# Empty edge slots that name different nodes, and expert rows added into the output by accumulating scatters

### What does this kernel compute?

```python
# x: (3125, 256) f32, 50000 edges src/dst with 18 attributes, 16 heads
h = layernorm(x); qkv = h @ Wqkv + bqkv
qe = q[src] * SCALE + edge_attr @ Wq_rpe + bq_rpe
ke = k[dst] + edge_attr @ Wk_rpe + bk_rpe
attn = segment_softmax(sum_over_head_dim(qe * ke), src)
x = x + segment_sum(v[dst] * attn, src)

xn = layernorm(x) * gamma + beta
top_vals, top_idx = top_k(xn @ Wr + br, 2)          # 8 experts
w = softmax(top_vals)
for e in range(8):
    y += (gelu(xn @ W1[e] + b1[e]) @ W2[e] + b2[e]) * w_full[..., e]
return x + y
```

### What was edited?

A padding record names node p * 12 + j for its partition p and place j of a block of 12, so 1,536 different nodes, instead of node 0. The residual sum x is stored to the output during routing. The gates are computed per chunk during routing and travel with the routed rows (260 instead of 258 values). A tile's results are multiplied by the gate on VectorE and added into the output by a scatter that accumulates in the transfer; indices beyond the last node are dropped. The scatter of tile t waits until that of t - 2 has landed, and also for t - 1 where the expert changes. The results table, its loads, the combining and the stores behind it are gone.

```diff
@@ padding records @@
+            nc.gpsimd.iota(padrec[:, :, F_T:F_T + 1].bitcast(I32), [[1, PADG], [0, 1]], base=0,
+                           channel_multiplier=PADG).then_inc(S["pad_ready"], 1)
@@ sync: x and its attention are stored into the output while the rows are routed @@
+            for c in range(NCH):
+                sp.wait_ge(S["prep"], c * PREP + 2)
...
+                sp.dma_start(out[first * P:(first + blocks) * P, :].rearrange("(b p) d -> p b d", p=P),
+                             xs[:, first:first + blocks, :]).then_inc(S["out_begun"], 16)
+            sp.dma_start(out[(NB - 1) * P:N, :], xs[0:TAIL, NB - 1, :]).then_inc(S["out_begun"], 16)
@@ sync: the end @@
             for k in range(TR):
                 sp.wait_ge(S[f"stored{k}"], 16 * (NT // TR))
-            for c in range(NCH):
-                ge(sp, S["combined"], TOP * CB * (c - 1))
-                sp.dma_start(yg[c % 2][:, :, :], results_of[:, c * CB:(c + 1) * CB, :]).then_inc(S[f"yg_ready{c % 2}"], 16)
-            for c in range(NCH):
-                sp.wait_ge(S["combined"], TOP * CB * (c + 1))
-                first = c * CB
-                blocks = CB if c + 1 < NCH else CB - 1
-                sp.dma_start(out[first * P:(first + blocks) * P, :].rearrange("(b p) d -> p b d", p=P),
-                             xs[:, first:first + blocks, :]).then_inc(S["out_done"], 16)
-            sp.dma_start(out[(NB - 1) * P:N, :], xs[0:TAIL, NB - 1, :]).then_inc(S["out_done"], 16)
-            sp.wait_ge(S["out_done"], 16 * (NCH + 1))
@@ gpsimd: one scatter per tile of 128 routed rows @@
+            pool.wait_ge(S["out_begun"], 16 * (NCH + 1))
+            pool.wait_ge(S["needs"], 3)
             for t in range(NT):
+                need = 16 * ((t - 1) // TR + 1)
+                if t > TR:
+                    need = pool.value_load(needs_i[0:1, t:t + 1], min_val=16, max_val=16 * (NT // TR))
                 pool.wait_ge(S["y_copied"], t + 1)
-                nc.gpsimd.indirect_dma_start(results_dram, bass.IndirectOffsetOnAxis(dest[:, t:t + 1], 0),
-                                             yt[t % TR][:, :], None).then_inc(S[f"stored{t % TR}"], 16)
+                if t:
+                    pool.wait_ge(S[f"stored{(t - 1) % TR}"], need)
+                if t >= 2:
+                    pool.wait_ge(S[f"stored{(t - 2) % TR}"], 16 * ((t - 2) // TR + 1))
+                nc.gpsimd.indirect_dma_start(out, bass.IndirectOffsetOnAxis(dest[:, t:t + 1], 0), yt[t % TR][:, :], None,
+                                             bounds_check=N - 1, oob_is_err=False, compute_op=ALU.add).then_inc(S[f"stored{t % TR}"], 16)
@@ vector: gates per chunk, inside the chunk's slot computation @@
+                dve.wait_ge(S["gate_exp"], 2 * c + 2)
+                did(V.tensor_scalar(g_sum[:, :], g_exp[:, :], 1.0, None, ALU.add))
+                settle()
+                did(V.reciprocal(g_first[:, :], g_sum[:, :]))
+                settle()
+                did(V.tensor_tensor(g_second[:, :], g_first[:, :], g_exp[:, :], ALU.mult))
+                settle()
+                did(V.tensor_copy(hn[:, bass.ds(c * CB, CB), R_W1:R_W1 + 1], g_second[:, :].unsqueeze(2)))
+                did(V.tensor_tensor(hn[:, bass.ds(c * CB, CB), R_DW:R_DW + 1], g_first[:, :].unsqueeze(2), g_second[:, :].unsqueeze(2), ALU.subtract))
                 settle()
                 V.tensor_copy(slot[:, bass.ds(c * CC, CC)], slotf[:, :]).then_inc(S["slot_ready"], 1)
@@ vector: a tile's result, and its combining @@
-                V.tensor_tensor(yt[k][:, :], bank[5 + k][:, 0:DIM], b2s[:, bass.ds(ex * DIM, DIM)], ALU.add).then_inc(S["y_copied"], 1)
+                V.tensor_scalar(yt[k][:, :], ysum[k][:, :], gate[k][:, 0:1], None, ALU.mult).then_inc(S["y_copied"], 1)
...
-            for c in range(NCH):
-                dve.wait_ge(S[f"yg_ready{c % 2}"], 16 * (c // 2 + 1))
-                for q in range(CB):
-                    b = c * CB + q
-                    V.scalar_tensor_tensor(xs[:, b, :], yg[c % 2][:, q, 0:DIM], w0[:, b:b + 1], xs[:, b, :], ALU.mult, ALU.add)\
-                        .then_inc(S["combined"], 1)
-                for q in range(CB):
-                    b = c * CB + q
-                    dve.wait_ge(S["combined"], TOP * CB * c + q + 1)
-                    V.scalar_tensor_tensor(xs[:, b, :], yg[c % 2][:, q, DIM:TOP * DIM], w1[:, b:b + 1], xs[:, b, :], ALU.mult, ALU.add)\
-                        .then_inc(S["combined"], 1)
@@ scalar: gates of the chunk before, between two steps of a chunk @@
+            def gates(c):
+                act.wait_ge(S["router"], c * ROUTER + 2 * CB + 4)
+                ge(act, S["slots"], c * SLOTS)
+                A.activation(g_exp[:, :], behind[:, :], ACT.Exp).then_inc(S["gate_exp"], 1)
+
+                A.activation(warm[:, :], ones[:, 0:1], ACT.Sqrt).then_inc(S["gate_exp"], 1)
+
             roots(0)
             normed_turned(0)
-            with act.Fori(1, NCH) as c:
+            for c in range(1, NCH):
                 roots(c)
+                gates(c - 1)
                 normed_turned(c)
```

More of the change, by code:

```diff
@@ L100, in gnn_ffn @@
     PADG = 12
-    assert (NSLOT // P) % PADG == 0 and STK % 2 == 0 and STK <= P
+    assert P * PADG <= N and (NSLOT // P) % PADG == 0 and STK % 2 == 0 and STK <= P
     TOP = 2
@@ L109, in gnn_ffn @@
     TR = 3
-    RWD = DIM + 2
-    R_TOK, R_FIRST = DIM, DIM + 1
+    RWD = DIM + 4
+    R_TOK, R_FIRST, R_W1, R_DW = range(DIM, DIM + 4)
     REGION = NB * P + P
     NULL = NX * REGION
-    DUMP = TOP * NB * P
     CC = CB * TOP
@@ L125, in gnn_ffn @@
     routed_dram = nc.dram_tensor("routed_rows", (NULL + P, RWD), F32, kind="Internal").ap()
-    results_dram = nc.dram_tensor("expert_results", (DUMP + TOP * NT, DIM), F32, kind="Internal").ap()
-    results_of = results_dram[0:DUMP, :].rearrange("(b p n) d -> p b (n d)", p=P, n=TOP)
     rec_groups = rec_dram[LEAD:LEAD + NSLOT, :].rearrange("(g p j) r -> g p (j r)", p=P, j=G)
@@ L271, in gnn_ffn @@
         acc = sb("acc", [P, NB * AW])
-        w0 = sb("w0", [P, NB])
-        w1 = sb("w1", [P, NB])
         slot = sb("slot", [P, NC], I32)
         texp = sb("texp", [P, NT])
+        again = sb("again", [1, NT])
+        needs = sb("needs", [1, NT])
+        needs_i = sb("needs_i", [1, NT], I32)
         texp_i = sb("texp_i", [1, NT], I32)
@@ L278, in gnn_ffn @@
         fill_i = sb("fill_i", [1, NX], I32)
-        dest_sum = [sb(f"dest_sum{n}", [P, 1]) for n in range(TR)]
-        spare = sb("spare", [P, NT])
+        round_no = sb("round_no", [1, NT])
+        more = [sb(f"more{n}", [P, 1]) for n in range(TR)]
+        gate = [sb(f"gate{n}", [P, 1]) for n in range(TR)]
         dest = sb("dest", [P, NT], I32)
@@ L296, in gnn_ffn @@
         topi = sb("topi", [P, CB, 8], U32)
-        tops = sb("tops", [P, NB, TOP])
+        behind = sb("behind", [P, CB])
+        g_exp = sb("g_exp", [P, CB])
+        g_sum = sb("g_sum", [P, CB])
+        g_first = sb("g_first", [P, CB])
+        g_second = sb("g_second", [P, CB])
+        warm = sb("warm", [P, 1])
         topf = sb("topf", [P, CC])
-        e1 = sb("e1", [P, NB])
         hit = sb("hit", [P, NX, CC])
@@ L325, in gnn_ffn @@
         hidT = [sb(f"hidT{n}", [P, HID]) for n in range(TR)]
+        ysum = [sb(f"ysum{n}", [P, DIM]) for n in range(TR)]
         yt = [sb(f"yt{n}", [P, DIM]) for n in range(TR)]
-        yg = [acc[:, n * CC * DIM:(n + 1) * CC * DIM].rearrange("p (q d) -> p q d", q=CB) for n in range(2)]
         ffn.close()
@@ L341, in gnn_ffn @@
             mend_exp mend_summed mend_done init_ready ex_w ex_small rowc token_no den prep prep_act
-            norm_ready hnT_done xnT_ready logit_done router hit_ready counted slots slot_ready route route_act filled
-            zrows_ready sent0 xt_ready0 xt_ready1 xt_ready2 tx_done xt_copied dest_summed dest_ready h_done h_summed
-            gelu_done th_done hT_copied y_done y_copied stored0 stored1 stored2 yg_ready0 yg_ready1 combined out_done
+            norm_ready hnT_done xnT_ready logit_done router hit_ready counted slots slot_ready route gate_exp filled
+            zrows_ready sent0 xt_ready0 xt_ready1 xt_ready2 tx_done xt_copied more_ready gate_ready dest_ready h_done h_summed
+            gelu_done th_done hT_copied y_done y_copied stored0 stored1 stored2 out_begun needs y_summed out_done
             acc_in0 acc_in1 acc_in2 acc_in3 acc_in4 rows_begun""".split()
         S = {n: sem(n) for n in names}
-        SLOTS, ROUTE = 7, 18
+        SLOTS, ROUTE = 12, 18
         WINDOWS, MEND = 10, 7
@@ L425, in _ @@
                 sp.dma_start(wraw[r + NA:r + AUG, DH:2 * DH], bk_rpe.rearrange("(a n) -> a n", a=1)).then_inc(S["in_small"], 16)
-            sp.wait_ge(S["pad_ready"], 3)
+            sp.wait_ge(S["pad_ready"], 4)
             for f in range(NSLOT // P // PADG):
@@ L508, in _ @@
             sp.dma_start(routed_dram[NULL:NULL + P, :], zrows[:, :]).then_inc(S["filled"], 16)
+            for c in range(NCH):
```

(39 more changed lines are left out.)

### Where does the old version spend its time?

The page is one execution under the profiler, slowest core; times in us unless marked ns, Lnnn a source line. Parts: engine busy times, 40 slices in busy tenths (PEclk is TensorE's granted clock), DMA queues, the critical chain, the costliest instruction groups (busy, mean ns, idle before and its releaser), DMA issues.

```text
span 1750.8 us, 36328 instructions
## 1 busy us (share of the span) xinstructions
PE 1340.6 (77%) x8040; PEld 1020.3 (58%) x8041; DVE 1052.8 (60%) x3549; ACT 666.8 (38%) x2278; POOL 984.8 (56%) x1031
## 2 busy tenths in 40 slices
PE   5847787777777738998999999986762439999990
PEld 5736666666666526776777777764552426666660
DVE  6566666666666637776877777774453624444444
ACT  4412232222222225565666666663332312232220
POOL 1057777777777767777777777774420651212120
PEclk9956656556566669999999999998895559999995
DMA  9921111111111158998888888889954231111116
GB/s 249 390 93 39 38 37 39 39 39 37 39 38 40 43 155 264 275 278 261 259 261 259 255 257 256 253 242 158 166 112 164 79 112 49 60 54 57 57 45 229
DMA packets 186766, 252.93 MB, mean 144 GB/s; under 512 B 65654, under 2 KB 148348, under 8 KB 186328
## 3 DMA queue, kind: packets, MB, share of 16 engines
q0 software_dynamic: 49552, 139.31, 29.0%
q1 hardware_dynamic: 137160, 113.09, 21.0%
HBM read 177.61 MB, written 74.66 MB: 144 GB/s over the span
## 4 chain that ended last, share of the span: by engine, by line
PE 29%; POOL 18%; DMA 18%; issue 13%; DVE 9%; SPq 8%; ACT 3%; DVEq 0%; ACTq 0%; POOLq 0%
POOL sorted_edges L603 12%; DMA node_sums<-sums 7%; PE bank L1668 7%; POOL kv L618 6%; PE bank L1684 6%; PE bank L1575 5%; DMA kv<-kv_table,rec 4%; DMA sorted_edges<-recb,pos 3%; SPq L429 3%; DVE same L786 2%; PE bank L1553 2%; PE bank L1550 2%; PE bank L1547 2%; PE bank L1676 1%; DMA acc<-expert_results 1%
## 5 line engine op out<-in xcount | busy, mean ns | idle before, releaser
L618 POOL DMA_INDIRECT kv<-kv_table,rec x492 | 467.3, 950 | 194.0 <-issue 132.6
L603 POOL DMA_INDIRECT sorted_edges<-recb,pos x392 | 398.9, 1018 | 217.4 <-issue 115.6
L1575 PE MATMUL bank<-wv,ohw 128*128 128x272 f32 x984 | 254.3, 402 | 15.8 <-ACT sums L1324 15.8
L1575 PEld LDWEIGHTS bank<-wv,ohw 128*128 128x128 f32 x984 | 182.5, 196 | 52.0 <-issue 18.2
L654 POOL DMA_INDIRECT expert_results<-yt,dest x57 | 54.7, 959 | 225.0 <-DVE yt L1169 225.0
L933 DVE TENSOR_TENSOR wv<-kv,bank 128x1024 f32<-128x1024 f32 x123 | 148.9, 1210 | 28.0 <-ACT bank L1315 28.0
L1487 PEld LDWEIGHTS bank<-cnt,loBT 128*128 128x128 f32 x784 | 127.7, 255 | 9.0 <-issue 8.5
L1487 PE MATMUL bank<-cnt,loBT 128*128 128x25 f32 x784 | 131.9, 324 | 0.5 <-DVE cnt L766 0.3
L1547 PE MATMUL bank<-Wrpe,eaT 116*128 116x256 bf16 x492 | 98.0, 281 | 43.4 <-DMA kv<-kv_table,rec 34.9
L1324 ACT ACTIVATE sums<-bank 128x272 f32<-128x272 f32 x123 | 48.9, 398 | 208.4 <-DMA node_sums<-sums 113.0
L1668 PE MATMUL bank<-W1s,xtT 128*128 x228 | 115.4, 629 | 15.6 <-issue 8.5
(11 more groups left out here) (257 smaller groups left out, 2776.1 us busy)
## 6 DMA issues: line engine op xcount, KB each, us to landing
sorted_edges<-padrec SPq DMA_DIRECT2D x41, 360.0 KB
rec<-sorted_edges SPq DMA_DIRECT2D x123, 120.0 KB
node_sums<-sums SPq DMA_DIRECT2D x123, 119.0 KB
qw<-q_table SPq DMA_DIRECT2D x123, 96.0 KB
kv<-kv_table,rec POOLq DMA_INDIRECT x492
xt<-routed_rows SPq DMA_DIRECT2D x57, 129.0 KB, 2.1
acc<-expert_results SPq DMA_DIRECT2D x5, 1280.0 KB, 6.4
sorted_edges<-recb,pos POOLq DMA_INDIRECT x392
```

The lines of the kernel that those rows point to most:

```text
L603: nc.gpsimd.indirect_dma_start(rec_dram, bass.IndirectOffsetOnAxis(pos[k][:, j:j + 1], 0), recb[k][:, j, :], None).then_inc(S[f"scat{k}"], 16)
L618: nc.gpsimd.indirect_dma_start(kv[k][:, j, :], None, kv_dram, bass.IndirectOffsetOnAxis(rec[k][:, j, F_T:F_T + 1].bitcast(I32), 0)).then_i ...
L1575: mm = T.matmul(bank[2][:, 0:AW], oh32[k][:, :], wv[k % 2][:, j, :, :].rearrange("p h d -> p (h d)"), start=(j == 0), stop=(j == G - 1))
```

### What were the times without the change?

| | us |
|---|---|
| median of 3 runs | 1748.07 |
| the profiled execution, its own time | 1752.54 |
| its span in the trace | 1750.8 |
| attention groups, first to last gather | about 650 to 1287 |
| one gather to the next, GpSimd, at 700 to 1200 | 1.27 (500 / 394) |
| routing in 5 chunks, from one to the next | 15 |
| one expert tile to the next | 4.8 |
| scatter of a tile's results, from issue to landing, median | 2.4 |
| VectorE operation on one column (128x1) | 0.16 to 0.21 |
| last tile's results ready | 1706.0 |

### What was predicted before the run?

The prediction took GpSimd's pace of gathers to bound the attention groups and TensorE the tiles. It summed 1748 - 45 (attention) - 36 (end) + 4 (routing) = 1671 us, with a range of 1652 to 1692.

### What happened to the run time?

Run time went down by 3.7%.

The changed kernel takes 1685.78 us (median of 4 runs, 1684.90 to 1686.12) where the kernel before took 1748.53 us (median of 4): a ratio of 0.9632, with a 95% interval of 0.9612 to 0.9653, so 63 us less. The span of its profiled execution is 1683.7 us.

What follows compares the result with a forecast made beforehand.

Steps and rivals of the forecast that it cites:

- The empty groups: Attention gathers behind the last edge, all padding: 35 us less at GpSimd's earlier pace, 5 us less from a shorter drain.
- The groups with edges: Mixed attention groups, where GpSimd rarely waits and the rest is hidden behind its issue: 5 us less.
- The end: After the last tile's scatter: 38 us of loads, combining and stores removed, 2 us allowed for accumulating landing; 36 us gained.
- Routing: Five small VectorE operations ahead of each chunk's slots, about 0.9 us a chunk: 4 us more on the path.
- The tiles: Expert tiles stay bound by TensorE at 4.8 us; a scatter may take two tiles, 9.6 us, before the next waits.
- The strongest way to a slower kernel: Accumulating scatter landing in 13 us: 6.5 us a tile, 97 us more over 57 tiles, about 1768 us; slower given 0.03.

### Why was the prediction right, and where its terms were off?

The main cause of the outcome is two removals. The first is reads of one row: the attention table is sized for the worst case, and its last 16 groups of 123 hold only empty slots, which all named node 0. From 1190 to 1240 us, in that stretch, a packet of the gathers took 373 ns instead of 198, the transfers moved 157 GB/s instead of 256, and the gathers came some 1.9 us apart instead of 1.26. With the padding naming 1,536 different nodes alone, the kernel took 1706.3 us instead of 1745.9, 39.6 us less. Put on top of the rest of the change, the same padding took the kernel from 1720.8 to 1685.8 us, 35.0 us. The second is the end: the loads, the combining and the stores behind the last expert tile took from 1712.5 to 1750.8 us, and with everything but the padding changed the kernel took 1720.8 us, 25.1 us less than before.

The prediction was 1671 us, in a range of 1652 to 1692, and 1685.8 was measured: direction and mechanism right, the gain of 77 us too high by 14. Term by term, on the traces:

- **The empty groups, 35 us by GpSimd's pace and 5 us by a shorter rest behind it: right.** The prediction set the pace of the groups before against that of the groups behind the last edge. The 64 gathers of the 16 empty groups came 1.82 us apart before (1171.7 to 1286.2 us) and 1.26 after (1174.1 to 1253.4), which is 35 us; the stretch from the last gather to the load of the sums went from 43.3 to 38.1 us. The mechanism was read from a profile that showed full DMA engines and a low rate together, which is not a stretch limited by bytes. GpSimd felt it through the other loads of a group, which were late beside the slow packets: from 1190 to 1300 us it waited 29.9 us for the rows of queries, and in the changed kernel not at all. Two variants confirm it. With three different rows in each gather the kernel took 1686.8 us, as fast as with 1,536 nodes; with every empty slot naming node 1500 a packet took 382 ns again and the kernel 1723 and 1735 us. The Trainium skill, page "DMA: Bandwidth & Descriptors", section "Latency and other measured facts", has another case in which the layout in memory decides the rate: copies of a tile whose rows lay 4 or 8 MiB apart in HBM moved 103 GB/s where those of rows 512 KiB apart moved 207, which it puts down, as an inference that is not verified, to streams that meet in one channel of the memory. Here the rate fell from 256 to 157 GB/s with reads of one row and not of rows far apart; no run here shows where in the memory the reads meet.
- **The groups with edges, 5 us: not there.** The prediction took some gain from fewer repeated reads in them. GpSimd's issue sets the pace there, and it started its gathers 1.261 us apart in both traces, with packets at 198 and 201 ns. The 50,000 edges of the input fill 54,624 slots in these groups, so about 11 slots of 128 are empty, and those do not make one row a bottleneck. Two pairs of kernels differ in the padding alone, and they disagree on the time from the first gather to the first of the empty groups: 539.9 us with node 0 and 536.2 with different nodes where the combining was the old one, 537.7 and 539.6 where it was the new one. So the padding has no steady effect there, and runs differ by some 4 us. Besides, the first gather of the changed kernel started 2.6 us later (634.4 against 631.8), which the prediction had not counted and whose cause was not tried.
- **The end, 36 us: 32.4.** This is the step of the prediction that failed in its reasoning. It counted 38 us removed (the loads, the combining and the stores) and 2 us more for the landing of an accumulating transfer. The removal was right. It took the scatter at 1706.0 us for the last one, while the last went out at 1709.34, but both readings have the same landing at 1712.4. The 2 us were not there: over the 57 scatters the landing went up from 2.4 to 3.8 us in the median, but the last one, which holds no row, landed after 2.7 us where it had taken 3.1, so that the last results were followed by the last landing after 3.5 us instead of 3.4. What was not counted is GpSimd's own drain at the end of the program: 8.6 us long, of which 5.4 outlast SyncE's wait for the last landing. Before, it ran under the combining and cost nothing. Without the scatters of the last two tiles, which hold no row, GpSimd starts its drain at 1665.2 instead of 1674.9 us, the time from the last results to the end falls from 9.3 to 1.4 us, and the kernel takes 1676.3 us. So the 36 us came near by two errors that partly cancel, 2 us for a landing that did not lengthen and nothing for 5.4 us of drain.
- **Routing, 4 us more: 2.3 us.** The prediction counted 0.9 us a chunk for five small VectorE operations. A chunk went from 14.9 to 15.7 us, and the time from the first chunk to the last chunk's scatters from 69.1 to 72.2 us, 3.1 more. The scatters behind them took as long as before, and the last of the routed rows landed 0.9 us sooner (2.5 against 3.45 us), which is why 2.3 remain.
- **The tiles, no change: 1.0 us more over 57.** The prediction held the tiles to be bound by TensorE and the scatter to have room, since it may take two tiles' time. TensorE kept the pace (about 4.6 us a tile in both kernels; the prediction had 4.8), and the accumulating scatter's 3.8 us to landing fits into one tile's time.

The strongest way to a slower kernel was an accumulating scatter that took 13 us to land; it took 3.8. Against the traces' 67 us, the terms miss by 7 us in the attention stage, 4 at the end and 1 in the tiles, and give back 2 in routing; the remaining 4 us of the 14 is the profiled execution before, which lay that much above its median.

### What carries over to other kernels?

Padding is work: give empty slots of a gather different rows (three different ones in a gather of 128 were enough here), above all where a table sized for the worst case ends in groups of padding alone, and look for such stretches by full DMA engines at a low rate. When a stage at the end is removed, look for what ran hidden under it: here GpSimd's drain after its last indirect transfer became the end of the kernel, and leaving out transfers that carry nothing was worth another 7 to 9 us (0.4 to 0.6%).

### What did the runs show of the hardware?

- Gathers of 128 rows of 1,792 bytes that all name one row of the table: 373 and 382 ns a packet of about 3.6 KB (6.10 MB in 1708 packets), against 195 ns with rows spread over 1,536 and 180 ns over 12 (three in each gather). In the groups with edges, where about 11 slots of 128 named that row, the packets took 198 ns, and 201 when they no longer did.
- GpSimd's drain at the end of the program took 8.4 to 8.6 us after accumulating scatters and 10.1 us after plain ones. It stood in the trace beside the last scatter and ended about 7 us after that scatter's issue was over where the scatter accumulated (1676.7 to 1683.5), and 9 us where it was plain (1710.3 to 1719.2). What sets its length was not tried.
- An indirect scatter of 128 rows of 1 KB kept GpSimd 0.96 us and landed in 2.4 us; accumulating and with a bound that drops indices, 1.56 us and 3.8 us (medians of 57; the two were not told apart). The last one, all of whose indices were dropped, landed in 2.7 us. The Trainium skill, page "DMA: Bandwidth & Descriptors", section "SWDGE vs HWDGE vs iDMA", ties accumulation in a transfer to those that GpSimd issues; that is how this kernel issues it, and no run here tried another engine.
